# Norm factors spread through DRAM, the graph bias in bf16 pieces, tokens by identity

## The diff under test

- The factors of the first and last norm are written to a DRAM tensor and read back by a transfer that repeats them on all partitions; the matmuls, the copies by ScalarE and the waits for them go. The transfers for `adj`, `bc`, `cst` and `w1` are issued behind the factors of the first norm.
- The graph bias is split into three bf16 pieces (VectorE), transposed with the identity (TensorE), copied (VectorE), and added by one bf16 matmul with a 0/1 matrix per sequence and direction.
- The token sum takes the features already computed with their bias (`selfT`) through the identity, and adds the output biases by the identity too, in place of three matmuls.
- The offset of the first norm's second use moves from GpSimd to VectorE, with a sum prepared by GpSimd.
- `START` goes from 9 to 10 fillers, `FILL["units"]` from 2 to 3; some calls are reordered.

```diff
-START = 9
-FILL = {"units": 2, "copies": 2, "graph_exps": 3}
+START = 10
+FILL = {"units": 3, "copies": 2, "graph_exps": 3}
...
+            sp.wait_ge(s_AB0, 2)
+            sp.dma_start(rows0, AB0T[:, :, :].rearrange("p n b -> p (n b)")).then_inc(d_col0, 16)
             sp.dma_start(adj_sb[:, :], adj).then_inc(d_adj, 16)
             sp.dma_start(bc_sb[:, :], bc.to_broadcast([P, BC_N])).then_inc(d_bc, 16)
             sp.dma_start(cst_sb[:, :], cst_d).then_inc(d_cst, 16)
+            sp.wait_ge(d_col0, 16)
+            sp.dma_start(AB0[:, :, :, :].rearrange("p d n b -> p (d n b)"),
+                         rows0.rearrange("d c -> (d c)").unsqueeze(0).to_broadcast([P, D * 2 * NB])).then_inc(d_row0, 16)
             sp.dma_start(w1_sb[:, :], w1).then_inc(d_w1, 16)
...
             def tokens(b):
-                pe.matmul(at, xT1[:, b, :], w1c("self"), start=True, stop=False)
-                pe.matmul(at, dnz[:, b, :], QP1[:, b, :], start=False, stop=False)
-                pe.matmul(at, onesP[0:1, :], bsum1[0:1, :], start=False, stop=True).then_inc(b_tok, 1)
+                pe.matmul(at, selfT[:, b, :], ident, start=True, stop=False)
+                pe.matmul(at, ident, bsum1[:, :], start=False, stop=True).then_inc(b_tok, 1)
...
+            def edges_t():
+                pe.wait_ge(s_Bp, 4)
+                pe.wait_ge(a_max, G + 1)
+                for b in SEQ:
+                    last = pe.matmul(bank[0][:, b * S:(b + 1) * S], Bp[:, b, :, :].rearrange("p d n -> p (d n)"), identB[:, :],
+                                     start=True, stop=True)
+                last.then_inc(s_BT, 1)
             def graph_bias(b, d):
-                pe.wait_ge(s_Bc, 1)
+                pe.wait_ge(s_BTs, 1)
+                pe.wait_ge(s_sel3, 1)
                 pe.wait_ge(a_at, NB)
-                pe.matmul(bank[S1_BANK[b][d]][:, 0:H0 * NG], ident, Bc[:, b, d, :].unsqueeze(1).to_broadcast([P, H0, NG]),
-                          start=True, stop=False)
+                rows = slice(64 * d, 64 * d + 3 * NG)
+                pe.matmul(bank[S1_BANK[b][d]][:, 0:H0 * NG], BT[rows, b, :], sel3[rows, :], start=True, stop=False)
...
@@ TensorE's program @@
             for c in range(NC0):
                 scores_t(0, c)
-            gain_rows()
             maxima_t(1)
...
             values(1, 0)
+            edges_t()
             values_t(0)
...
             graph_bias(0, 0)
             features(0)
             graph_bias(1, 1)
+            graph_bias(0, 1)
             keys(0)
             queries(0)
-            graph_bias(0, 1)
             graph_values(0)
+            tokens(0)
             graph_bias(1, 0)
             input_t(1)
-            tokens(0)
             graph_scores(0, 0)
...
             units_t(0)
-            final_rows()
             project_turned(0, 0)
             project_turned(0, 1)
-            pe.wait_ge(s_row3s, 1)
             project_rest(0, 0)
...
@@ VectorE @@
+            def edge_pieces():
+                def piece(n):
+                    return Bp[:, :, :, n * NG:(n + 1) * NG]
+                dve.tensor_copy(piece(0), Bc[:, :, :, :]).then_inc(s_Bp, 1)
+                dve.wait_ge(s_Bp, 1)
+                dve.tensor_tensor(Br[:, :, :, :], Bc[:, :, :, :], piece(0), ALU.subtract).then_inc(s_Bp, 1)
+                dve.wait_ge(s_Bp, 2)
+                dve.tensor_copy(piece(1), Br[:, :, :, :]).then_inc(s_Bp, 1)
+                dve.wait_ge(s_Bp, 3)
+                dve.tensor_tensor(piece(2), Br[:, :, :, :], piece(1), ALU.subtract).then_inc(s_Bp, 1)
+            def edge_pieces_s():
+                dve.wait_ge(s_BT, 1)
+                dve.tensor_copy(BT[:, :, :], bank[0][:, 0:NB * S].rearrange("p (b q) -> p b q", b=NB)).then_inc(s_BTs, 1)
...
+            def offset1(b):
+                dve.wait_ge(a_xo, b + 1)
+                dve.tensor_tensor(hb1[:, b, :], bank[A_BANK[b]][:, 0:D], xo0[:, b, :], ALU.add).then_inc(a_hb, 1)
...
             edge_offsets()
+            edge_pieces()
+            edge_pieces_s()
             attended_sums(0)
```

More of the change, by code:

```diff
@@ L67 @@
 WC_COLS, WC_N = columns(("gb", 2 * D), ("self_q", D), ("sb", 2 * D), ("proj", 2 * D))
-BC_COLS, BC_N = columns(("bp0", D), ("b_self", D), ("bout", 2 * D), ("attn_b", D), ("ff_b", D),
+BC_COLS, BC_N = columns(("bp0", D), ("bout", 2 * D), ("attn_b", D), ("ff_b", D),
                         ("w_bias", NL), ("b_bias", 1))
-CST_COLS, CST_N = columns(("bd_k", H0 * NG), ("bd_v", NC1 * HC * HD0), ("rope", 2 * S), ("sel12", HG))
+CST_COLS, CST_N = columns(("bd_k", H0 * NG), ("bd_v", NC1 * HC * HD0), ("rope", 2 * S), ("sel12", HG), ("sel20", NG))
 def build(nc, x, early, cond_r, w0, w1, wc, bc, cst_d, adj, w2, w_rest, masks, out):
@@ L115, in build @@
         gln2 = sb("gln2", [P, NB])
-        AB3 = sb("AB3", [P, NB, 2, D])
+        AB3 = sb("AB3", [P, D, 2, NB])
+        rows0 = nc.dram_tensor("rows0", (P, 2 * NB), F32, kind="Internal").ap()
+        rows3 = nc.dram_tensor("rows3", (P, 2 * NB), F32, kind="Internal").ap()
         QP1 = sb("QP1", [P, NB, D])
@@ L126, in build @@
         emb1 = sb("emb1", [P, NB])
-        bself1 = sb("bself1", [P, D])
         bsum1 = sb("bsum1", [P, D])
@@ L132, in build @@
         Bc = sb("Bc", [P, NB, 2, NG])
+        Br = sb("Br", [P, NB, 2, NG])
+        Bp = sb("Bp", [P, NB, 2, 64], BF16)
+        BT = sb("BT", [P, NB, S], BF16)
+        sel3 = sb("sel3", [P, H0 * NG], BF16)
         tab = sb("tab", [P, 3, NB])
@@ L197, in build @@
         lab = sb("lab", [P, NB * 2 * NG * NL], where=early_tiles)
-        AB0 = sb("AB0", [P, NB, 2, D], where=early_tiles)
+        AB0 = sb("AB0", [P, D, 2, NB], where=early_tiles)
         xn = sb("xn", [P, NB, D], where=early_tiles)
@@ L209, in build @@
         xb0 = sb("xb0", [P, NB, D], where=early_tiles)
+        xo0 = sb("xo0", [P, NB, D], where=early_tiles)
         h1 = sb("h1", [P, NB, D], where=early_tiles)
@@ L247, in build @@
         s_qp, s_qps = sem("s_qp"), sem("s_qps")
-        s_row0, s_row0s = sem("s_row0"), sem("s_row0s")
+        d_col0, d_row0 = sem("d_col0"), sem("d_row0")
         s_AB2 = sem("s_AB2")
@@ L251, in build @@
         s_sums, s_cqT, s_cqTs, s_emb = sem("s_sums"), sem("s_cqT"), sem("s_cqTs"), sem("s_emb")
-        s_AB3, s_row3, s_row3s = sem("s_AB3"), sem("s_row3"), sem("s_row3s")
-        s_lab, s_labw, s_cnt, s_vb, s_Bc = sem("s_lab"), sem("s_labw"), sem("s_cnt"), sem("s_vb"), sem("s_Bc")
+        s_AB3, d_col3, d_row3 = sem("s_AB3"), sem("d_col3"), sem("d_row3")
+        s_lab, s_labw, s_cnt, s_vb, s_Bc, s_Bp, s_BT, s_BTs, s_sel3 = sem("s_lab"), sem("s_labw"), sem("s_cnt"), sem("s_vb"), sem("s_Bc"), sem("s_Bp"), sem("s_BT"), sem("s_BTs"), sem("s_sel3")
         a_st, a_mean, a_ve, a_rstd = sem("a_st"), sem("a_mean"), sem("a_ve"), sem("a_rstd")
@@ L261, in build @@
         a_rc, a_at, a_atT, a_atS, a_o = sem("a_rc"), sem("a_at"), sem("a_atT"), sem("a_atS"), sem("a_o")
-        a_xb, a_h1, a_bn, a_ve1, a_rs = sem("a_xb"), sem("a_h1"), sem("a_bn"), sem("a_ve1"), sem("a_rs")
+        a_xb, a_xo, a_h1, a_bn, a_ve1, a_rs = sem("a_xb"), sem("a_xo"), sem("a_h1"), sem("a_bn"), sem("a_ve1"), sem("a_rs")
         a_hb, a_tn, a_x1 = sem("a_hb"), sem("a_tn"), sem("a_x1")
@@ L307, in build @@
         SHIFT_BANK, OT_BANK, JOIN_BANK = [1, 3], [[5, 4], [3, 0]], [6, 5]
-        MLP_BANK, ROW3_BANK = 2, 0
+        MLP_BANK = 2
         def pj_bank(*what):
@@ L337, in _ @@
             sp.dma_start(mask_sb[:, :, :, :], masks).then_inc(d_mask, 16)
+            sp.wait_ge(s_AB3, 2)
+            sp.dma_start(rows3, AB3T[:, :, :].rearrange("p n b -> p (n b)")).then_inc(d_col3, 16)
+            sp.wait_ge(d_col3, 16)
+            sp.dma_start(AB3[:, :, :, :].rearrange("p d n b -> p (d n b)"),
+                         rows3.rearrange("d c -> (d c)").unsqueeze(0).to_broadcast([P, D * 2 * NB])).then_inc(d_row3, 16)
             for b in SEQ:
@@ L348, in busy @@
                     pe.matmul(bank[into][:, :], warm[:, 0:P], warm[:, :], start=True, stop=True)
-            def broadcast(into, column):
-                return pe.matmul(into, row_bcast(column), ident, start=True, stop=True)
             pe.wait_ge(s_const, 1)
@@ L399, in value_products @@
                 last.then_inc(a_v, 1)
[L401 to L407, removed]
             def condition_rows():
@@ L500, in tokens @@
                 pe.wait_ge(b_qs, 2 * b + 2)
-                pe.wait_ge(s_vconst, 2)
+                pe.wait_ge(s_vconst, 1)
                 at = bank[A_BANK[b]][:, 384:512]
-                pe.matmul(at, xT1[:, b, :], w1c("self"), start=True, stop=False)
-                pe.matmul(at, dnz[:, b, :], QP1[:, b, :], start=False, stop=False)
-                pe.matmul(at, onesP[0:1, :], bsum1[0:1, :], start=False, stop=True).then_inc(b_tok, 1)
+                pe.matmul(at, selfT[:, b, :], ident, start=True, stop=False)
+                pe.matmul(at, ident, bsum1[:, :], start=False, stop=True).then_inc(b_tok, 1)
             def keys(b):
@@ L567, in weighted @@
```

(64 more changed lines are left out.)

## The program it belongs to

```python
# layer 0: conditioned norm, 16-head attention, the same norm again (gamma, beta from the condition)
h = gamma * (norm(x) * ln_g + ln_b) + beta
h1 = attention(h) @ Wp.T + bp + x
x = gamma * (norm(h1) * ln_g + ln_b) + beta + h1
# layer 1: graph attention over the first 20 tokens, two directions d
self_feat = concat(x, cond) @ W_self.T + b_self       # cond only where the row of x has a sum other than 0
aff = q @ k / sqrt(dh);  aff = where(adj.sum(-1) > 0, aff, -9e15) + (adj @ w_bias + b_bias)
out = self_feat + sum over d of (softmax(aff) @ kv @ Wout[d] + bout[d])
x = x + relu(out)
# layer 2: norm, rotary 16-head attention and gated MLP in parallel, both added to x
# layer 3: x = rmsnorm(x) * (1 + scale) + shift, scale and shift from the quantised condition
```

## Baseline

| what | before |
|---|---|
| median time, 2 runs | 90.63 us (90.53 to 90.73) |
| the profiled execution's time / its span | 90.83 / 88.6 us |
| spans of the 8 cores | 86.0 to 88.6 us |
| busy TensorE / its weight loads | 77.5 / 63.1 us |
| busy VectorE / ScalarE / GpSimd | 63.0 / 37.9 / 19.8 us |
| share of the chain that ended last: TensorE / VectorE / issue | 65% / 14% / 7% |

### Its profile

How to read it: one execution, slowest core, us unless ns; L and a number is a source line. 1 busy time by engine, 2 the same in 40 slices (tenths; PEclk the granted TensorE clock), 3 DMA queues, 4 the chain that set the end, 5 groups by cost and what they waited for, 6 DMA issues and landing times.

```text
span 88.6 us, 2228 instructions; the slowest of 8 cores (86.0 to 88.6 us)
## 1 busy us (share of the span) xinstructions
PE 77.5 (88%) x865; PEld 63.1 (71%) x865; DVE 63.0 (71%) x238; ACT 37.9 (43%) x79; POOL 19.8 (22%) x47
## 2 busy tenths in 40 slices
PE   4969999799796999999899997997789999999900
PEld 1326897677643787779689976774679999999900
DVE  0347839995285771995879979999999929962371
ACT  5033492288731421673472172406641808544000
POOL 7260000877005295600033300000000300000220
PEclk9999999999999999999999999999999999999998
DMA  1789983000003870007920000000000000000002
GB/s 45 85 228 236 151 300 143 7 0 7 0 0 78 322 314 0 0 7 259 352 99 0 0 11 0 0 0 0 4 7 0 0 7 0 0 0 7 0 0 59
DMA packets 2030, 6.05 MB, mean 68 GB/s; under 512 B 226, under 2 KB 996, under 8 KB 1764
## 3 DMA queue, kind: packets, MB, share of 16 engines
q1 hardware_dynamic: 2020, 5.91, 23.1%
HBM read 5.78 MB, written 0.13 MB: 67 GB/s over the span
## 4 chain that ended last, share of the span: by engine, by line
PE 65%; DVE 14%; issue 7%; DMA 5%; ACT 3%; POOL 1%; SPq 1%; POOLq 1%; DVEq 0%
PE bank L668 8%; PE bank L611 5%; PE bank L656 5%; DMA wc_sb<-in_wc 5%; PE bank L385 4%; PE bank L435 3%; PE bank L544 3%; DVE turnedT L1080 2%; PE bank L538 2%; DVE junk L1098 2%; PE bank L687 2%; PE bank L352 2%; PE bank L601 2%; PE bank L695 2%; PE bank L678 2%
## 5 line engine op out<-in xcount | busy, mean ns | idle before, releaser
L611 PEld LDWEIGHTS bank<-uT,w_sb 128*128 128x128 f32 x64 | 7.7, 192 | 1.1 <-issue 0.5
L348 PE MATMUL bank<-warm 128*128 128x512 bf16 x18 | 7.1, 534 | 1.3 <-POOL warm L1517 1.3
L611 PE MATMUL bank<-uT,w_sb 128*128 128x128 f32 x64 | 8.1, 277 | 0.0
L668 PE MATMUL bank<-V,P 128*128 128x65 f32 x64 | 7.7, 274 | 0.0
L1431 ACT ACTIVATE P<-P 128x512 f32<-128x512 f32 x8 | 4.9, 629 | 6.6 <-DVE P L1124 6.6
L668 PEld LDWEIGHTS bank<-V,P 128*128 128x128 f32 x64 | 7.5, 192 | 0.2 <-issue 0.2
L1098 DVE CUSTOM_DVE_ANT_0 junk<-bank,mask_sb 128x128 f32<-128x128 f32 x32 | 7.0, 286 | 0.0
L1124 DVE TENSOR_TENSOR P<-bank,mask_sb 128x512 f32<-128x512 f32 x8 | 5.1, 682 | 1.7 <-PE bank L660 1.7
L880 DVE TENSOR_REDUCE m<-bank 128x4 f32<-128x512 f32 x8 | 5.0, 682 | 1.7 <-PE bank L385 1.7
L1608 POOL TENSOR_TENSOR xm<-xb,mlp 128x128 f32<-128x128 f32 x2 | 0.9, 460 | 20.2 <-ACT mlp L1443 20.2
L1350 ACT ACTIVATE P<-bank 128x512 f32<-128x512 f32 x8 | 4.4, 602 | 1.9 <-PE bank L438 1.9
(11 more groups left out here) (226 smaller groups left out, 198.5 us busy)
## 6 DMA issues: line engine op xcount, KB each, us to landing
w_sb<-in_w SPq DMA_DIRECT2D x1, 1536.0 KB, 8.3
w_rest_sb<-in_w_rest SPq DMA_DIRECT2D x1, 1280.0 KB, 7.0
w_sb<-in_w SPq DMA_DIRECT2D x1, 528.0 KB, 10.3
adj_sb<-in_adj SPq DMA_DIRECT2D x1, 440.0 KB, 8.0
bc_sb<-in_bc SPq DMA_DIRECT2D x1, 390.0 KB, 8.8
cst_sb<-in_cst_d SPq DMA_DIRECT2D x1, 362.0 KB, 9.5
wc_sb<-in_wc SPq DMA_DIRECT2D x1, 320.0 KB, 5.9
mask_sb<-in_masks SPq DMA_DIRECT2D x1, 256.0 KB, 7.3
```

Source lines behind the costliest of these rows:

```text
L348: pe.matmul(bank[into][:, :], warm[:, 0:P], warm[:, :], start=True, stop=True)
L611: last = pe.matmul(at[:, (2 * e + t) * S:(2 * e + t + 1) * S], w2_sb[:, w0:w0 + P], uT2[:, b, :], start=True, stop=True)
L668: last = pe.matmul(st_bank(b, r)[:, c * (HD2 + 1):(c + 1) * (HD2 + 1)], P2[:, b, r, c * S:(c + 1) * S], V2[:, b, G * c + r, :], start=True ...
```

## On the chip

The kernel now needs 8.8% more time.

| what | before | after |
|---|---|---|
| median time | 90.82 us (90.21 to 92.77, 10 runs) | 98.84 us (96.5 to 100.05, 11 runs) |
| ratio of after to before | | 1.088, 95% interval 1.081 to 1.096 |
| the profiled execution's time / its span | 90.83 / 88.6 us | 96.96 / 94.7 us |
| spans of the 8 cores | 86.0 to 88.6 us | 90.0 to 94.7 us |
| mean granted TensorE clock of the 8 cores | 0.973 to 0.998 | 0.890 to 0.960 |

The change made the kernel slower by 8.8%. The first thing to read is the table's last line: the cores' mean clocks fell. By the rule that compares the two dies twelve of the 13 executions of the kernel after count as slow ones; the profiled one, 96.96 us, counts as fast and shows the fall all the same.

What follows compares the result with a forecast made beforehand. TensorE was taken as the limit where the change acts, with the chain of waits through it in the graph stage. 1.8 + 0.3 + 0.3 + 0.3 - 0.3 - 0.1 = 2.3 us saved gave 88.3 us, range 87.1 to 89.7.

Steps and rivals of the forecast that it cites:

- The transfers through DRAM have many microseconds of slack.: Writing the norm factors to DRAM and reading them back was claimed to leave many microseconds of slack; no cost was counted.
- The strongest way to the other side: TensorE gaps between 29 and 34 us lower its clock; some 3.5 us of work takes twice as long, ending about 91.8 us.
- The graph stage: Bias matmuls and token sums on TensorE's chain: 1.8 of 2.3 us counted, since part only fills ScalarE and VectorE time.
- The four bias matmuls: In the graph stage, each was to go from 0.54 to 0.15 us as one bf16 pass; four save 1.5 us.
- The last norm's rows: Its 0.89 us of rows stood behind a copy that must be awaited anyway; removal was to give 0.3 us.
- The first norm's rows: Removing these 1.09 us was to give 0.3 us, because the exponentials then limit.
- the offset: The 0.46 us wait before the norm's result, mostly for GpSimd's offset, was to give 0.3 us by using VectorE beforehand.
- the tenth starting filler: It might raise the clock sooner and win back the third filler's 0.4 us; a net cost of 0.1 us was counted.
- The bias pieces: Four short VectorE operations, two transposes and a copy were added; VectorE had 2.37 us idle, 0.3 us counted lost.
- the token sums: In the graph stage, each loses its bias row of 0.41 us on the chain, 0.8 us in all.

## Review

### Why the prediction was wrong

**The main cause: TensorE's clock.** 88.3 us were forecast, a gain; measured were 98.84 us beside 90.82. In the changed kernel TensorE's granted clock falls to 0.50 (1.2 GHz) at 14 to 18 us on all eight cores of the profiled execution and stays there for 7 to 21 us. What such a fall costs is seen in a version that issues the adjacency, the biases and the constants ahead of the factors' write (called mended below): two cores of one execution ran alike up to 14 us; the one whose clock then fell for 17 us reached the transpose of the next norm at 47.36 us, the other, whose clock stayed up, at 41.95. They ended at 92.2 and 85.2 us. The Trainium skill, page "TensorE: Matmul & The Clock Gate", Part 1, says that "the default state is throttled, and activity releases the throttle"; the trace agrees as far as it shows the two levels, 1.00 and 0.50, and a fall during an idle stretch of 3.4 us. It does not agree for the way back up: on the core just named TensorE was busy for 9.00 of 9.00 us, and the clock stayed at 0.50.

**Two parts of the change bring long falls.** The first is the removal of the eight matmuls that spread the first norm's factors. The prediction counted their 1.09 us as a gain of 0.3 us and gave them no part in the clock. With them alone out of the kernel before, and ScalarE's copy of their result with them, its quickest runs took 93.29 and 94.6 us beside 90.67 to 90.83, a ratio of 1.035 (1.004 to 1.067), with falls of 6.8 or 13.7 us on seven of eight cores. Fillers in their place, in the mended version and without the copy, left falls of 3.4 us that were over by 21 us; two cores fell again later, behind a wait that the profile does not explain. So these matmuls brought the clock back early (the mended version without fillers, whose falls lasted 7 to 17 us, was measured on another chip); what starts the fall is not shown to be their absence, as in the mended version without fillers the two longest falls start at 14.5 to 14.7 us, ahead of their place. With fillers in two earlier waits as well no core's clock fell before 29 us in the profiled execution, and the two quickest of five runs took 89.55 and 90.21 us, the slowest 97.26. The second part is the wait of the next point.

**"The transfers through DRAM have many microseconds of slack."** This step failed for what stands behind them. The factors themselves have the slack, but the 2 KB write of them took 4.3 us, and the adjacency transfer behind it landed 7.2 to 8.7 us after its issue. In the kernel before with only its issue put behind the same wait it landed after 3.1 to 5.2 us, and the time did not change (90.77 us beside 90.84). ScalarE's cast of the adjacency stands in order ahead of the copies that the transposed scores need, so TensorE waited 2.2 to 3.6 us there, 0.46 us before. The Trainium skill, page "DMA: Bandwidth & Descriptors", section "Two DMAs through the same engine are not ordered", says that descriptors within a queue of one engine start in order; that the later transfer took some 4 us longer behind the write (medians of eight cores 8.2 and 3.9 us) fits it, though no run shows how the write holds it up.

What the wait costs without the clock is an estimate: with fillers that held the clock through it, five cores ended at 88.8 to 89.8 us, where undisturbed cores of the mended version ended at 85.2 to 85.7 us. The changed kernel's slowest core ends near 96.6 us (98.84 less the 2.2 to 2.3 us by which its time exceeds its longest span), so some 7 us of it are the clock's and about 4 us the wait's, the fillers' own time included. Against this stand a gain of 0.8 us (below) and the 2.6 us that the slowest core of the kernel before lost at its own start.

**The strongest way to the other side** was named as the clock: it was to fall at 29 to 34 us, in the graph stage, where the bias matmuls went, and the kernel to end at 91.8 us. The mechanism was the right one; place and price were not. It was charged with 3.5 us; it came at 14 to 18 us, for another reason, and one fall of 17 us cost 5.4 us. A fall at 29 to 34 us exists too: it is seen, for 3.4 us each, on three cores of the version with all waits filled.

**The gains were over-sized too.** A core of the kernel before and one of the mended version, both with the clock at 1.00 from 8 to 45 us, took 86.0 and 85.2 us: 0.8 us in place of 2.3. The graph stage, from the first input transpose to that of the next norm, took 16.82 and 15.78 us, a gain of 1.04 where 1.8 was counted. The four bias matmuls shrank from 2.16 to about 1.0 us, but most of what went had filled time that is waited for anyway: the first score matmul starts only 0.42 us earlier after that transpose (5.61 and 5.19 us). The last norm's rows gave nothing in place of 0.3: from that norm's transpose to the next one it is 4.63 and 4.62 us. The first norm's rows and the offset gave what was counted for them, 0.65 us in place of 0.6, between the first transposed scores and the input transpose (12.33 and 11.68 us). A cost that the sum left out took this back: VectorE now makes the factors ahead of the condition's rounding and waits 0.88 us for their matmul first, so the queries come later, and the first scores waited 0.99 us for them in place of 0.33. So the input transpose came at 26.18 and 26.17 us. A second cost was missed: the factors now lie with a step of 16 bytes, and the four last operations that read them take 0.45 and 0.39 us in place of 0.36 and 0.29. From the last sum to the last result it is 2.59 us in place of 2.30.

**A gain was hardly counted: the tenth starting filler.** The prediction charged 0.1 us for the fillers, from two in 0.85 us on the core that started at the slower pace; at the quicker one two take 0.59 us and three 0.81, and the third fits into a wait. With nine starting fillers (three profiles, 24 cores) the 64 matmuls of the first scores took over 2.1 us, up to 3.34, on 11 cores; with ten (six profiles, 48 cores) on two, 2.20 and 2.27 us. No run has the tenth filler alone, and the scores also start later there.

**What held.** The bias pieces found room on VectorE, the bias matmuls and the token sums are as short as forecast within 0.1 us, and the last norm's factors came long before their use.

**Open.** On seven cores, in four of the versions, TensorE waits 1.3 to 2.7 us between 19 and 25 us for nothing that the profile names. It is seen only in kernels with the read back through DRAM, though not in the profile of the changed kernel itself. In three of the seven waits a packet of the queue that brings program code is moved, in the others none, so a late fetch is a guess. Why one core's clock falls and the next one's stays, at the same program, is not shown either.

### What to carry to other kernels

Matmuls that are off the work's critical path may still hold TensorE's clock: before taking them out, look at the granted clock around them, and run the kernel with them out alone, or with fillers in their place. In a program on eight cores the slowest one is the time, so a fall that hits one core in four costs as much as one that hits all. A tiny transfer, here 2 KB in 128 rows of 16 bytes, need not be cheap for what stands behind it in the queue, and an engine that runs in order passes that wait to work that has nothing to do with the late data.

### What was not expected of the hardware

A 2 KB write of 128 rows took 3.9 to 5.6 us to land on the eight cores of the changed kernel, and a 440 KB transfer behind it landed some 4 us later than without it. TensorE was busy for 9.00 of 9.00 us at a granted clock of 0.50 (22 to 31 us, a core of the mended version) and the clock did not rise: a busy row of 9s is no proof of the clock. Nor is the clock's own row at the start: on the slowest core of the kernel before it reads 9 while 64 matmuls take 3.28 us, which take 2.07 us on the quickest. Reading fp32 with a step of 16 bytes cost VectorE 0.09 to 0.10 us for 128 elements, 0.45 us in place of 0.36.
